# A ring of four PSUM banks, and the clip of the root on ScalarE, in a gated recurrent stage

### Which function is being tuned?

```python
def _rglru_layer(x, cw, cb, wrw, wrb, wiw, wib, la, wow, nw):
    xp = jnp.pad(x, ((0, 0), (KCONV - 1, 0), (0, 0)))
    x_conv = cb + sum((xp[:, k:k + Lx, :] * cw[:, k] for k in range(KCONV)))
    r_t = jax.nn.sigmoid(x_conv @ wrw.T + wrb)
    i_t = jax.nn.sigmoid(x_conv @ wiw.T + wib)
    a_base = jax.nn.sigmoid(la.astype(jnp.float32)).astype(x.dtype)
    a_t = a_base ** (8.0 * r_t)
    b_t = jnp.sqrt(jnp.clip(1.0 - a_t * a_t, 1e-06, None)) * (i_t * x_conv)
    h = _parallel_scan(a_t, b_t)
    return _rmsnorm(h @ wow.T, nw)          # x * w * rsqrt(mean(x * x) + 1e-6)
```

### Which lines change?

The two gate banks and the two mean-square banks become one ring of four. Gate product i of a unit goes to bank i mod 4, and the mean squares to banks 2 and 3; a gate product waits for the sigmoid four before it, and products 2 and 3 of a unit wait for the logarithm that reads the mean square in their bank. The clip leaves VectorE: ScalarE computes relu(1 - 1e-6 - a2), and the logarithm adds 1e-6 back as its bias.

```diff
-        gate_ps = [st.ps(f"gate{k}") for k in range(2)]
+        ring = [st.ps(f"ring{k}") for k in range(4)]
         y_ps = [[st.ps(f"y{b}{o}") for o in range(DC)] for b in range(GB)]
-        ms_ps = [st.ps(f"ms{b}") for b in range(GB)]
...
+            nc.gpsimd.memset(least[:, 0:1], 1.0 - 1e-6).then_inc(s_const, 1)
+            nc.gpsimd.memset(least[:, 1:2], 1e-6).then_inc(s_const, 1)
...
-                        nc.scalar.activation(dst[:, o, b], gate_ps[(n - 1) % 2][:], ACT.Sigmoid,
+                        nc.scalar.activation(dst[:, o, b], ring[(n - 1) % 4][:], ACT.Sigmoid,
...
             def root(u):
-                act.wait_ge(s_v, u + 1)
-                own.after(nc.scalar.activation(A2[u % 2][:], A2[u % 2][:], ACT.Ln, scale=-1.0))
+                act.wait_ge(s_a2, DC * (u + 1))
+                own.after(nc.scalar.activation(A2[u % 2][:], A2[u % 2][:], ACT.Relu, scale=-1.0, bias=least[:, 0:1]))
+                own.after(nc.scalar.activation(A2[u % 2][:], A2[u % 2][:], ACT.Ln, bias=least[:, 1:2]))
                 nc.scalar.activation(A2[u % 2][:], A2[u % 2][:], ACT.Exp, scale=0.5).then_inc(s_root, 1)
...
-                    own.after(nc.scalar.activation(RS[n % 2][:], ms_ps[b][:], ACT.Ln, bias=eps[:]))
+                    nc.scalar.activation(RS[n % 2][:], ring[2 + b][:], ACT.Ln, bias=eps[:]).then_inc(s_ms_read, 1)
+                    act.wait_ge(s_ms_read, n + 1)
...
-                    n = 2 * DC * GB * u + i + 1
-                    if n >= 3:
-                        pe.wait_ge(s_gate, n - 2)
+                    n = 2 * DC * GB * u + i
+                    if u >= 2 and i in (2, 3):
+                        pe.wait_ge(s_ms_read, GB * (u - 2) + i - 1)
+                    elif n >= 4:
+                        pe.wait_ge(s_gate, n - 3)
                     for k in range(DC):
-                        mm = nc.tensor.matmul(gate_ps[(n - 1) % 2][:], W[:, l, m, k, o * P:(o + 1) * P],
+                        mm = nc.tensor.matmul(ring[i % 4][:], W[:, l, m, k, o * P:(o + 1) * P],
...
             def mean_squares(u):
                 for b in range(GB):
                     pe.wait_ge(s_sq, DC * (GB * u + b + 1))
-                    if u >= 1:
-                        pe.wait_ge(s_rs, GB * (u - 1) + b + 1)
+                    if u + 1 < UNITS:
+                        pe.wait_ge(s_gate, 2 * DC * GB * (u + 1) + 2 * DC * GB - GB + b + 1)
+                    else:
+                        pe.wait_ge(s_ms_read, GB * (u - 1) + b + 1)
...
-            def decay_square(u):
-                dve.wait_ge(s_a2, DC * (u + 1))
-                nc.vector.tensor_scalar(A2[u % 2][:], A2[u % 2][:], 1.0, -1e-6, ALU.subtract, ALU.min).then_inc(s_v, 1)
...
             for step in range(UNITS + 1):
-                if step < UNITS:
-                    decay_square(step)
                 if step + 2 < UNITS:
                     conv(step + 2)
```

More of the change, by code:

```diff
@@ L103, in recurrent_layers @@
         eps = st.sb("eps", [P, 1])
+        least = st.sb("least", [P, 2])
         shape = [P, DC, GB, S]
@@ L129, in recurrent_layers @@
         s_a2 = st.sem("a2_ready")
-        s_v = st.sem("v_ready")
         s_la_used = st.sem("m_ready")
@@ L139, in recurrent_layers @@
         s_ms = st.sem("mean_square_product")
+        s_ms_read = st.sem("mean_square_read")
         s_rs = st.sem("rms_ready")
@@ L250, in _ @@
             conv_start(0)
-            act.wait_ge(s_const, 5)
+            act.wait_ge(s_const, 7)
             for l in range(LAYERS):
@@ L282, in _ @@
         def _(pe):
-            pe.wait_ge(s_const, 5)
+            pe.wait_ge(s_const, 7)
             def gate_products(u, first, last):
@@ L315, in mean_squares @@
                     pe.wait_ge(s_sq, DC * (GB * u + b + 1))
-                    if u >= 1:
-                        pe.wait_ge(s_rs, GB * (u - 1) + b + 1)
+                    if u + 1 < UNITS:
+                        pe.wait_ge(s_gate, 2 * DC * GB * (u + 1) + 2 * DC * GB - GB + b + 1)
+                    else:
+                        pe.wait_ge(s_ms_read, GB * (u - 1) + b + 1)
                     for k in range(DC):
-                        mm = nc.tensor.matmul(ms_ps[b][:], mean_w[:], SQ[(GB * u + b) % 2][:, k],
+                        mm = nc.tensor.matmul(ring[2 + b][:], mean_w[:], SQ[(GB * u + b) % 2][:, k],
                                               start=(k == 0), stop=(k == DC - 1))
@@ L399, in _ @@
             dve.wait_ge(s_cv, 16)
-            dve.wait_ge(s_const, 5)
+            dve.wait_ge(s_const, 7)
             conv(0)
```

### What did one profiled run look like?

How to read it: one execution, slowest core, us unless ns; L and a number is a source line. 1 busy time by engine, 2 the same in 40 slices (tenths; PEclk the granted TensorE clock), 3 DMA queues, 4 the chain that set the end, 5 groups by cost and what they waited for, 6 DMA issues and landing times. The chain is left out here.

```text
span 2026.8 us, 33251 instructions
## 1 busy us (share of the span) xinstructions
PE 1669.0 (82%) x9891; PEld 1120.9 (55%) x9892; DVE 1186.5 (59%) x1954; ACT 1079.9 (53%) x2276; POOL 614.3 (30%) x560
## 2 busy tenths in 40 slices
PE   4988988662499689899999999933799999999990
PEld 1333333351399646443444444431699999999990
DVE  6999998497511164357999999357333333333324
ACT  6777776540033234136788888623455555555554
POOL 0000000000166321211222222110477777777760
PEclk9999999766599889988999999875799999999995
DMA  5000000124122196602333334058344444444427
GB/s 171 1 0 0 0 0 0 44 81 168 23 68 66 41 335 220 105 15 64 78 95 93 97 96 104 23 192 271 83 68 72 68 72 68 69 66 69 70 24 249
DMA packets 145737, 173.69 MB, mean 86 GB/s; under 512 B 29139, under 2 KB 110430, under 8 KB 145504
## 3 DMA queue, kind: packets, MB, share of 16 engines
q1 hardware_dynamic: 104160, 128.29, 21.0%
q0 software_dynamic: 33248, 43.71, 12.4%
q10 hardware_dynamic: 8224, 0.39, 0.2%
HBM read 111.50 MB, written 66.19 MB: 88 GB/s over the span
## 5 line engine op out<-in xcount | busy, mean ns | idle before, releaser
L1309 PEld LDWEIGHTS f_ht_ps<-f_XT,f_WS 128*128 128x128 f32 x2912 | 356.8, 194 | 15.3 <-DVE f_WS L1402 2.7
L1309 PE MATMUL f_ht_ps<-f_XT,f_WS 128*128 128x128 f32 x2912 | 359.9, 277 | 3.2 <-ACT f_XT L1350 2.1
L2129 DVE TENSOR_REDUCE att_MX<-att_s_ps 128x2 f32<-128x1024 f32 x256 | 305.6, 1217 | 70.7 <-PE att_s_ps L1885 70.3
L1317 PE MATMUL f_y_ps<-W,f_HT 128*128 x1456 | 344.1, 379 | 0.0
L1275 POOL DMA_INDIRECT moe<-f_Y,TOK x182 | 278.4, 1530 | 180.7 <-ACT f_Y L1375 127.6
L2092 ACT ACTIVATE att_PT<-att_st_ps 128x512 f32<-128x512 f32 x512 | 278.4, 594 | 80.3 <-PE att_st_ps L1910 72.9
L1317 PEld LDWEIGHTS f_y_ps<-W,f_HT 128*128 128x128 f32 x1456 | 262.6, 190 | 28.3
L1402 DVE COPY f_WS<-W 128x1024 f32 x182 | 135.2, 743 | 205.0 <-PE f_ht_ps L1309 104.4
L1266 POOL DMA_INDIRECT XG<-x,TOK x182 | 192.2, 1056 | 205.6 <-issue 135.4
L297 PE MATMUL rec_gate<-rec_XC,rec_W 128*128 128x512 f32 x384 | 188.4, 644 | 68.9 <-ACT rec_R L199 42.8
L1910 PE MATMUL att_st_ps<-att_Q,att_K 50*128 50x512 f32 x512 | 223.9, 493 | 19.4 <-ACT att_PT L2092 19.1
(11 more groups left out here) (271 smaller groups left out, 2204.3 us busy)
## 6 DMA issues: line engine op xcount, KB each, us to landing
W<-in_w SPq DMA_DIRECT2D x48, 512.0 KB, 10.0
att_Q<-qk_pairs SPq DMA_DIRECT2D x192, 64.0 KB, 2.9
att_K<-qk_pairs SPq DMA_DIRECT2D x192, 64.0 KB, 3.0
qk_pairs<-prj_HI SPq DMA_DIRECT2D x16, 512.0 KB, 3.8
qk_pairs<-prj_LO SPq DMA_DIRECT2D x16, 512.0 KB, 5.1
hidden<-in_xT SPq DMA_DIRECT2D x8, 512.0 KB, 7.5
x<-n_Y SPq DMA_DIRECT2D x8, 512.0 KB, 3.0
prj_X<-x SPq DMA_DIRECT2D x8, 512.0 KB, 8.7
```

Source lines behind the costliest of these rows:

```text
L1309: mm = nc.tensor.matmul(ht_ps[r % 2][:, f * P:(f + 1) * P], WS[r % 2][:, at:at + P], XT[r % 2][:, c], start=(c == 0), stop=(c == DC - 1))
L1317: mm = nc.tensor.matmul(y_ps[r % 2][:], HT[r % 2][:, f], W2[:, bass.ds(e * W_EXPERT + f * D, D)], start=(f == 0), stop=(f == FC - 1))
L2129: nc.vector.tensor_reduce(MX[n % 2][:, qc, :, p], s_ps[m % 2][:], AX.X, ALU.max).then_inc(s_mx, 1)
```

### What were the times without the change?

| what | us |
|---|---|
| time, median of three runs (range) | 2022.87 (2022.22 to 2026.19) |
| profiled execution, its span | 2028.56, 2026.8 |
| first, second, tenth, eleventh and twelfth product of root and input on VectorE begin at (L379) | 51.30, 77.11, 312.70, 340.98, 370.42 |
| last normalisation of the stage ends | 395.97 |
| ScalarE, per unit: convolution start, two passes (L188) | 2.37 |
| ScalarE: one sigmoid; two without a wait (L199) | 0.69; 1.26 |
| ScalarE: table load | 1.28 |
| ScalarE: squared decay, two passes (L219); ratio (L224); four squares (L238) | 2.19; 1.89; 2.06 |
| ScalarE: logarithm, exponential of the root (L228, L229) | 1.91, 1.91 |
| busy in the 30 us from 152 to 182: TensorE, VectorE, ScalarE | 26.38, 28.56, 22.30 |

### What happened to the run time?

The edit saved 1.1% of the run time.

The changed kernel took 2001.19 us (median of four runs, 1999.86 to 2002.70) against 2022.98 us before (median of four runs, one more than in the table above, 2022.22 to 2026.19): 0.989 of it, with a 95% interval of 0.9872 to 0.9907. The forecast was 2003 us. In the profiled executions the stage's last normalisation ends at 376.24 us instead of 395.97, which is 19.73 us earlier; the middle units, from the second product of root and input to the tenth, take (296.21 - 75.76) / 8 = 27.56 us each instead of 29.45.

The account below looks back on a forecast made before the run. VectorE was taken to pace the recurrent stage; units fall to 27.5 us, level with a ScalarE loop. Gains of 1.1 and 1.2, 15.6 and 2.5 us sum to 20.4 us, giving 2003 us, between 1996 and 2012.

Parts of the forecast that it names:

- the sum: Recurrent stage: the gains of first two, middle eight and last two units together, 20.4 us.
- the middle eight: Middle eight intervals of the recurrent stage: from an average of 29.45 us to 27.5 us each, giving about 15.6 us.
- the last two: Last two units, without convolution and waiting for the root: from 28.3 and 29.4 to about 27.6 us, giving 2.5 us.
- the first two: First two units of the recurrent stage: gains of 1.1 and 1.2 us.
- a loop of 27.3 us: Recurrent stage after the change: 17.8 us from convolution start through ScalarE's root, then 9.5 us of VectorE to the next normalise's end.
- The step that failed: Recurrent stage before the change: VectorE sets the pace, waiting only 1.00 and 0.26 us in a unit of 29.88 us.
- the forecast's reading: Recurrent stage before: VectorE's own work bounds the unit; without the 1.23 us clip and both waits, 27.39 us remain.
- The price of the pass on ScalarE: Root on ScalarE: an added pass of about 1.91 us, on a loop of 27.3 us level with VectorE.
- The feared table loads: Strongest way to slower: clip's function outside the loaded set, two more 1.28 us loads per unit, 30 us units, 2028 us.
- The rest of the kernel: Everything after the recurrent stage: nothing changes.

### Why was the prediction right, and which step of it was not?

**The time and the sum were right.** 2003 us was forecast between 1996 and 2012, and 2001.19 us measured. The forecast saw a sum of 20.4 us in this stage; the profiled stage gave 19.73. Interval by interval: the middle eight 15.6 us forecast and 15.1 measured; the last two 2.5 and 2.6; the first two 2.3 and 1.35, because in the second unit VectorE waits 1.08 us for the now longer root; the end of the stage, not counted, gave 0.63. That the time came out within 2 us of the forecast is in part luck: the first units gave 1 us less than forecast, the uncounted end 0.6 us more, and the medians differ by some 2 us more than the stage.

The sum did not need to know what set the pace before. It took the 29.45 us of a middle unit as measured and worked out only the pace after the change, 27.5 us, from VectorE's own 27.39 us and a loop of 27.3 us through ScalarE beside it. The unit came out at 27.56 us, and VectorE's own work at 27.31. So the number could be right while the reason given for the old pace was not.

**The step that failed is the first: that VectorE sets the pace of the kernel before.** VectorE worked 28.6 us of the 29.88 us unit that was read, and a share so close to the whole was taken for the bound. What set the pace of that unit was a loop of ScalarE with TensorE through the two gate banks. A product could start only when the sigmoid two before it had read its bank. So TensorE stood idle for 3.44 us until ScalarE, done with the means and a table load, had computed its first sigmoid, and then ScalarE waited for the products: 2.58 and 1.64 us in the first gate, 1.47 and 1.03 us in the second (before, timelines of TensorE and ScalarE; the sigmoid at 172.47 us, with the wait of 2.58 us, is in the rows of the trace before):

```profile
169.36 8.83 PE L297 MATMUL rec_gate<-rec_XC,rec_W 128*128 128x512 f32 x16 [3.44 <-ACT rec_R L199]
...
174.80 0.69 ACT L199 ACTIVATE rec_R<-rec_gate,rec_CV 128x512 f32<-128x512 f32 x1 [1.64 <-PE rec_gate L297]
...
180.39 0.69 ACT L199 ACTIVATE rec_I<-rec_gate,rec_CV 128x512 f32<-128x512 f32 x1 [1.47 <-PE rec_gate L297]
182.11 0.69 ACT L199 ACTIVATE rec_I<-rec_gate,rec_CV 128x512 f32<-128x512 f32 x1 [1.03 <-PE rec_gate L297]
```

Four of the eight middle units are of this kind, 29.76 to 29.89 us long. The other four took 29.07 us, and there the forecast's reading comes close: VectorE waited only 0.53 or 0.54 us, for the squared decay, and ScalarE's convolution start waited for VectorE's last normalisation. The two kinds differ in TensorE: the sixteen matmul instructions behind the idle stretch took 8.72 to 8.83 us in the long units and 7.13 us in three of the four short ones. The unit that the forecast read and the next one (windows of the kernel before; columns: length, then busy us and count of TensorE, its weight loads, VectorE, ScalarE and GpSimd, then TensorE's granted clock, share of DMA and GB/s):

```profile
165.01:194.90 29.89, 26.27 (x58) 11.07 (x57) 28.45 (x25) 22.32 (x26) 0.00 (x0) 0.94 0.00 0
194.90:223.97 29.07, 24.57 (x58) 10.48 (x57) 28.36 (x26) 22.39 (x26) 0.00 (x0) 1.00 0.00 1
```

Two runs show that VectorE's pass did not set the pace by itself. With the clip left out of the kernel before, and given to no engine, it took 2022.51 us, 0.9989 of before (0.9972 to 1.0006). Long units still took 29.89 us, so there the pass was free; short ones took 28.18 us instead of 29.07. On average that is 0.41 us per middle unit, not the 1.49 us of pass and wait that the forecast's reading asks for. With the clip moved to ScalarE while the two banks stayed, the kernel took 2042.49 us, some 18 us more than before, so ScalarE was on the loop.

| median us (mean middle unit of the profiled execution, us) | clip on VectorE | clip on ScalarE | no clip |
|---|---|---|---|
| two gate banks | 2024.11 (29.45) | 2042.49 (31.23) | 2022.51 (29.04) |
| ring of four banks | 2010.06 (28.44) | 2001.19 (27.56) | 1995.42 (27.31) |

**The main cause of the measured gain is the ring of four banks.** It lets two more products of the next unit be computed before ScalarE comes to their sigmoids. They no longer wait for a first sigmoid, but only until ScalarE has read the mean square that held their bank, and run while it finishes the means and loads its table set (changed kernel, timeline of TensorE; ScalarE's first sigmoid begins at 162.19):

```profile
159.02 3.70 PE L303 MATMUL rec_ring<-rec_XC,rec_W 128*128 128x512 f32 x8 [1.56 <-ACT rec_RS L249]
162.93 7.13 PE L303 MATMUL rec_ring<-rec_XC,rec_W 128*128 128x512 f32 x16 [0.20 <-ACT rec_R L201]
```

ScalarE's waits for gate products fall from 68.4 to 15.2 us between 32 and 350 us. The ring alone, with the clip left on VectorE, took 2010.06 us and ended the stage 16.19 us earlier than before; moving the clip on top of it brings the other 3.5 us (379.78 to 376.24 us at the stage's end). By the medians the shares are about 14 and 9 us; single runs of the ring alone lie between 2004.63 and 2012.43 us, and the profiled one was the fastest. A higher granted clock is not what the ring gave: the changed kernel's middle units take 27.55 or 27.56 us at 0.94 and at 1.00 alike, and the ring alone takes 28.44 us, less than the 29.07 us of the old units at 1.00.

Only with the ring does VectorE set the pace of every middle unit, at 28.44 us with the clip, and only then is its pass worth its time in each of them: 28.44 - 27.31 = 1.13 us, what lies from its start to the next pass's start, not the 1.23 us of its row.

**The price of the pass on ScalarE was right in kind.** The forecast put it on a loop from the last normalisation through sigmoids, decay, ratio, squares and root back to the normalisation, of 27.3 us, level with VectorE's 27.4, and expected 27.5. Measured are 27.56 us with the pass and 27.31 us, VectorE's own work, without it: 0.25 us for a pass of 2.02 us. The forecast's 17.8 us from the convolution start to the state product came out as 185.98 - 167.97 = 18.01 us. The missing 0.2 us are in two rows: the new pass took 2.02 us and not 1.91, and the logarithm, which now has a bias tensor, 2.00 us and not 1.91. The Trainium skill, "ScalarE: Activation LUTs", section "What ACT_TABLE_LOAD costs", says that an operand given as a pointer to one value per partition adds about 93 ns to such an instruction; the 0.09 us of the logarithm agree.

**The gain is not all of the clip's 1.13 us per unit.** In the last two units the root lies open, and with the ring each takes 27.56 us with the clip on ScalarE and 25.43 us with the clip on VectorE, where VectorE clips (324.12 to 325.34 us in the eleventh) while ScalarE squares (323.86 to 325.89). This takes 4.2 us back from the roughly 8 us that the move gives elsewhere, and by these rows a clip placed on VectorE in the last two units alone would keep most of them, which is an estimate: it was not tried.

**The feared table loads did not come.** The steps of the stage have the same 13 loads of the logarithm's set and 12 of the sigmoid's before and after, at 1283 ns each. The Trainium skill, "ScalarE: Activation LUTs", section "Table sets: the hidden batching unit", says that relu is in every set; the trace agrees for the one set that relu ran in.

**The rest of the kernel.** From the stage's end to the end of the span the profiled execution before took 1630.8 us and that after 1623.6 us. The forecast put this at nothing, and the runs give no reason to change that: with two banks and the clip on ScalarE this part took 1624.2 us, as short as with the ring. Single executions of the kernel before lie between 2016.36 and 2027.78 us, and the profiled one took 2028.56, so these 7 us, and the 2 us between the stage's 19.73 us and the 21.79 us of the medians, are within the scatter.

### What carries over to other kernels?

Look at who waits for whom before taking the busiest engine for the bound, and look at more than one unit: an engine that was busy 95% of the unit that was read was not its bound, and a neighbour with seven microseconds of short waits was on the loop that was, because its waits ran through two buffers. In four of the eight middle units, the shorter ones, the busiest engine was on the loop after all. Break such a loop first, with more buffers, and price each part in that state: the same move of a pass cost about 18 us with two banks and brought 3.5 us of the stage with four (about 9 us by the medians). A pass moved to an engine with idle time is nearly free only where another engine's work runs beside it, and it shows at full length where that work ends, as in the last units of a pipeline.

### What did the runs show of the hardware?

With two banks the kernel's units differ in length though their work is the same: with the clip left out they took 28.18 and 29.89 us in turn. TensorE's granted clock was 1.00 in the one and 0.94 in the other, that is, part of it at the lower of its two levels, 1.2 GHz. Both times TensorE had been idle for 3.44 us before sixteen matmul instructions (four gate products), and these took 7.13 us in one unit and 8.83 in the next (timeline of TensorE, two banks and no clip):

```profile
168.97 7.13 PE L299 MATMUL rec_gate<-rec_XC,rec_W 128*128 128x512 f32 x16 [3.44 <-ACT rec_R L201]
...
197.15 8.83 PE L299 MATMUL rec_gate<-rec_XC,rec_W 128*128 128x512 f32 x16 [3.44 <-ACT rec_R L201]
```

The 1.70 us between them are the 1.71 us between the units: on a loop through TensorE the clock is paid in full. With the clip on ScalarE and two banks the idle stretch was 4.65 us, and the same sixteen took 8.52 to 10.19 us in all eight middle units. What decides between the levels after the same idle stretch no run here shows.

With four banks the slower products are not paid for. In the changed kernel two neighbouring units, 27.56 and 27.55 us, had these granted clocks (windows, columns as above):

```profile
130.87:158.43 27.56, 26.00 (x56) 11.15 (x56) 27.23 (x24) 24.03 (x27) 0.00 (x0) 0.94 0.00 0
158.43:185.98 27.55, 24.57 (x56) 10.47 (x56) 27.21 (x23) 23.92 (x27) 0.00 (x0) 1.00 0.00 0
```

The ring takes the slow products off the path as well as the waits.
